# Full 64x64 inverses: products with P and sums on VectorE instead of squaring, queries' factors spread for a whole slab, block inverses scattered from two queues

### Which function is being tuned?

```python
x = x + 0.5 * ffn(layernorm(x))        # complex linear layer, unfolded from factors
x = x + attn(layernorm(x))             # gated delta rule, 16 heads of 64
x = x + 0.5 * ffn(layernorm(x))
# attn, for each head, token after token:
def step(S, inp):
    q_t, k_t, v_t, g_t, b_t = inp
    Sk = einsum('bhkv,bhk->bhv', S, k_t)
    delta = einsum('bhv,bhk->bhkv', v_t, k_t) - einsum('bhv,bhk->bhkv', Sk, k_t)
    S = exp(g_t)[..., None, None] * S + b_t[..., None, None] * delta
    return S, einsum('bhkv,bhk->bhv', S, q_t)
# q, k, v: projection, causal convolution over 4 tokens, k normed, q scaled
```

### Which lines change?

In stage I the transpose of p, its square and the sums by products with an identity are gone. TensorE forms p = m x, then p y, then p b, then p t, one product for each head and step. VectorE adds: b = y + p y, then b + p t into float32, then the scaling. ScalarE copies p (512 columns, not 1024), t = p b, and w. The pipeline has five TensorE steps, not four, and waits less at its start. In stage R the queries' factors are spread by two matmuls of 512 columns for each head pair and slab, not by 16 of 64 columns for each chunk (8 pairs and 8 chunks each way), in other PSUM banks. The scatter of unit 0's transposes is issued by ScalarE at the end of its stage R; the other three scatters stay on the SyncE queue, and each of the four has a semaphore of its own.

```diff
 def pe_prep(e, m, s, sl):
+        for x in range(2):
+            mm = e.matmul(qb, m.c_selb[64:80, i * 128:i * 128 + 128], m.gam[x][64:80, :],
+                          start=(x == 0), stop=(x == 1))
-        for pa in range(8):
-            for x in range(2):
-                mm = e.matmul(m.pp[2 + b][:, pa * 64:pa * 64 + 64], m.c_selb[64:80, pa * 128:pa * 128 + 128],
-                              m.gam[x][64:80, chl * 64:chl * 64 + 64], start=(x == 0), stop=(x == 1))
...
 def pe_inverse(e, m, s, sl):
-    e.wait_ge(s.rA, done(R_A, SLAB * (sl + 1)))
-    e.wait_ge(s.rV, done(R_V, SLAB * (sl + 1)))
...
-                e.wait_ge(s.tL[k // UCH], 256 * (sl + 1))
+                e.wait_ge(s.tL[k // UCH][0], 128 * (sl + 1))
...
-                e.matmul(hs(m.pp[0], h), hm(mt, h), hs(x0, h), start=True, stop=True)
-                mm = e.matmul(hs(m.pp[1], h), hs(x0, h), hm(mt, h), start=True, stop=True)
+                mm = e.matmul(hs(m.pp[0], h), hm(mt, h), hs(x0, h), start=True, stop=True)
...
-                e.matmul(hs(m.pp[2], h), hs(p[:, 512:1024], h), hs(p[:, 0:512], h), start=True, stop=True)
-                e.matmul(hs(m.pp[3], h), m.c_i64d[r0:r0 + 64, :], hs(y0, h), start=True, stop=False)
-                mm = e.matmul(hs(m.pp[3], h), hs(p[:, 0:512], h), hs(y0, h), start=False, stop=True)
+                mm = e.matmul(hs(m.pp[1], h), hs(p, h), hs(y0, h), start=True, stop=True)
...
-                e.matmul(hs(m.pp[4], h), m.c_i64d[r0:r0 + 64, :], hs(pb[:, 512:1024], h),
-                         start=True, stop=False)
-                mm = e.matmul(hs(m.pp[4], h), hs(pb[:, 0:512], h), hs(pb[:, 512:1024], h),
-                              start=False, stop=True)
+                mm = e.matmul(hs(m.pp[2], h), hs(p, h), hs(b, h), start=True, stop=True)
...
+                mm = e.matmul(hs(m.pp[3], h), hs(p, h), hs(x, h), start=True, stop=True)
...
 def dve_inverse(e, m, s, sl):
-            e.tensor_copy(m.ipb[ch % 2][:], m.ps[:, 1024:2048]).then_inc(s.iB, 1)
...
-            e.tensor_mul(gv(m.inv(ch, YB)), gv(m.pp[4]), m.col(ch, 2)).then_inc(s.iY, 1)
+            e.tensor_add(m.ipb[ch % 4][:], m.pp[1], m.inv(ch, YB)).then_inc(s.iB, 1)
...
+            e.tensor_add(m.xs[0][:], m.pp[3], m.ipb[ch % 4][:]).then_inc(s.iQ, 1)
+            e.wait_ge(s.iQ, ch + 1)
+            e.tensor_mul(gv(m.inv(ch, YB)), gv(m.xs[0][:]), m.col(ch, 2)).then_inc(s.iY, 1)
 def act_prep(e, m, s, sl):
+    scatter(e, m, s, sl, 0, 1)
 def act_inverse(e, m, s, sl):
-            e.activation(m.ipp[ch % 2][:], m.ps[:, 0:1024], AF.Copy).then_inc(s.iP, 1)
+            e.activation(m.ipp[ch % 4][:], m.pp[0], AF.Copy).then_inc(s.iP, 1)
...
+            e.activation(m.ipt[ch % 2][:], m.pp[2], AF.Copy).then_inc(s.iS, 1)
...
+def scatter(e, m, s, sl, k, x):
+    u = 2 * sl + k
+    e.wait_ge(s.tD[k], 32 * (sl + 1))
+    e.wait_ge(s.zP, u + 1)
+    for par in range(2):
+        for blk in range(4):
+            p0 = (blk // 2) * 64 + par * 32
+            r0, c0, off = par * 64 + blk * 16, blk * 16, (XB, YB)[x]
+            dst = m.xy[k][r0:r0 + 16, off:off + 2048].rearrange("r (q c) -> r q c", c=64)
+            e.dma_start(out=dst[:, :, c0:c0 + 16],
+                        in_=m.scr_t[u, x, p0:p0 + 32, blk % 2].rearrange("q r c -> r q c")
+                        ).then_inc(s.tL[k][x], 16)
...
 def sp_block_inverses(e, m, s, sl):
     for k in range(2):
         e.wait_ge(s.sV[k], done(S_V, sl + 1))
...
+        scatter(e, m, s, sl, k, 0)
+        if k == 1:
+            scatter(e, m, s, sl, 1, 1)
```

More of the change, by code:

```diff
@@ L128, in __init__ @@
         self.zP = a("inverse_tiles_zeroed_pool")
-        self.tL = [a("block_inverses_loaded%d" % i) for i in range(2)]
+        self.tL = [[a("block_%s_loaded%d" % (x, i)) for x in ("inverses", "transposes")] for i in range(2)]
         self.mo = a("m_off_blocks_pool")
-        self.iT = [a("inverse_%s_pe" % x) for x in "pbyw"]
+        self.iT = [a("inverse_%s_pe" % x) for x in "pbtyw"]
         self.iP = a("inverse_p_copied_act")
-        self.iB = a("inverse_b_copied_dve")
+        self.iB = a("inverse_b_added_dve")
+        self.iS = a("inverse_t_copied_act")
+        self.iQ = a("inverse_y_added_dve")
         self.iY = a("inverse_y_scaled_dve")
@@ L251, in sbuf @@
         self.vtm = [sb("vtm%d" % i, (128, UCH * 512), BF16) for i in range(2)]
-        self.qs = [sb("qs%d" % i, (128, UCH * 512), BF16) for i in range(2)]
+        qs = sb("qs", (128, SLAB * 512), BF16)
+        self.qs = [qs[:, i * UCH * 512:(i + 1) * UCH * 512] for i in range(2)]
+        self.qsall = qs[:].rearrange("p (c g t) -> p c g t", g=8, t=64)
         self.sst = [al("sst%d" % i, (128, 512), BF16, o1, 20576 + i * 1024) for i in range(2)]
@@ L261, in sbuf @@
         self.x2b = [self.x2s] + [al("x2b%d" % i, (128, 8 * 512), BF16, self.xy[i % 2]) for i in range(1, NSLAB)]
-        self.ipp = [al("ipp%d" % i, (128, 1024), BF16, o1, 10240 + i * 2048) for i in range(2)]
-        self.ipb = [al("ipb%d" % i, (128, 1024), BF16, o1, 14336 + i * 2048) for i in range(2)]
+        self.ipp = [al("ipp%d" % i, (128, 512), BF16, o1, 10240 + i * 1024) for i in range(4)]
+        self.ipb = [al("ipb%d" % i, (128, 512), BF16, o1, 14336 + i * 1024) for i in range(4)]
+        self.ipt = [al("ipt%d" % i, (128, 512), BF16, o1, (18944, 20576)[i]) for i in range(2)]
         self.Sm = sb("Sm", (128, 512))
@@ L537, in pe_prep @@
 def pe_prep(e, m, s, sl):
-    e.wait_ge(s.mA, done(M_A, SLAB * sl + SLAB - 1))
-    e.wait_ge(s.mV, done(M_V, SLAB * sl + SLAB - 1))
+    e.wait_ge(s.mA, done(M_A, SLAB * (sl + 1)))
+    e.wait_ge(s.mV, done(M_V, SLAB * (sl + 1)))
     e.wait_ge(s.gV, done(G_V, sl + 1))
-    for ch in range(SLAB * sl, SLAB * sl + SLAB):
-        chl, b = ch % SLAB, ch % 2
-        if chl >= 2:
+    for i in range(SLAB):
+        ch = SLAB * sl + i
+        kv, qb = m.ppb[6 + i % 2], m.pp[4 + i % 2]
+        if i >= 2:
             e.wait_ge(s.rA, at(R_A, ch - 2, "vt"))
@@ L547, in pe_prep @@
             r0, c0 = 64 * (h % 2), (h // 2) * 64
-            e.transpose(m.ppb[b][r0:r0 + 64, c0:c0 + 64], m.kqs(h, chl, 0), m.c_i64d[r0:r0 + 64, :])
-            v0 = (h // 2) * 512 + chl * 64
-            mm = e.transpose(m.ppb[b][r0:r0 + 64, 512 + c0:512 + c0 + 64],
+            e.transpose(kv[r0:r0 + 64, c0:c0 + 64], m.kqs(h, i, 0), m.c_i64d[r0:r0 + 64, :])
+            v0 = (h // 2) * 512 + i * 64
+            mm = e.transpose(kv[r0:r0 + 64, 512 + c0:512 + c0 + 64],
                              m.vst[r0:r0 + 64, v0:v0 + 64], m.c_i64d[r0:r0 + 64, :])
         mm.then_inc(s.rT, 1)
-        if chl >= 2:
+        if i >= 2:
             e.wait_ge(s.rV, at(R_V, ch - 2, "qs"))
-        for pa in range(8):
-            for x in range(2):
-                mm = e.matmul(m.pp[2 + b][:, pa * 64:pa * 64 + 64], m.c_selb[64:80, pa * 128:pa * 128 + 128],
-                              m.gam[x][64:80, chl * 64:chl * 64 + 64], start=(x == 0), stop=(x == 1))
+        for x in range(2):
+            mm = e.matmul(qb, m.c_selb[64:80, i * 128:i * 128 + 128], m.gam[x][64:80, :],
+                          start=(x == 0), stop=(x == 1))
         mm.then_inc(s.rT, 1)
 def pe_inverse(e, m, s, sl):
-    e.wait_ge(s.mA, done(M_A, SLAB * (sl + 1)))
-    e.wait_ge(s.mV, done(M_V, SLAB * (sl + 1)))
-    e.wait_ge(s.rA, done(R_A, SLAB * (sl + 1)))
-    e.wait_ge(s.rV, done(R_V, SLAB * (sl + 1)))
[L568 to L571, removed]
+    c0, c1 = SLAB * sl, SLAB * (sl + 1)
+    iT = s.iT
+    for k in range(SLAB + 4):
+        ch = c0 + k
+        if ch < c1:
             if k % UCH == 0:
-                e.wait_ge(s.tL[k // UCH], 256 * (sl + 1))
+                e.wait_ge(s.tL[k // UCH][0], 128 * (sl + 1))
             e.wait_ge(s.mo, ch + 1)
@@ L578, in pe_inverse @@
             for h in range(H):
-                e.matmul(hs(m.pp[0], h), hm(mt, h), hs(x0, h), start=True, stop=True)
-                mm = e.matmul(hs(m.pp[1], h), hs(x0, h), hm(mt, h), start=True, stop=True)
+                mm = e.matmul(hs(m.pp[0], h), hm(mt, h), hs(x0, h), start=True, stop=True)
             mm.then_inc(iT[0], 1)
         ch -= 1
-        if 0 <= k - 1 < SLAB:
+        if c0 <= ch < c1:
+            if ch % UCH == 0:
+                e.wait_ge(s.tL[(ch - c0) // UCH][1], 128 * (sl + 1))
@@ L584, in pe_inverse @@
             e.wait_ge(s.iP, ch + 1)
-            if k > 1:
-                e.wait_ge(iB, ch)
-            p, y0 = m.ipp[ch % 2], m.inv(ch, YB)
+            if ch > c0:
+                e.wait_ge(s.iB, ch)
+            p, y0 = m.ipp[ch % 4], m.inv(ch, YB)
             for h in range(H):
-                r0 = 64 * (h % 2)
-                e.matmul(hs(m.pp[2], h), hs(p[:, 512:1024], h), hs(p[:, 0:512], h), start=True, stop=True)
-                e.matmul(hs(m.pp[3], h), m.c_i64d[r0:r0 + 64, :], hs(y0, h), start=True, stop=False)
-                mm = e.matmul(hs(m.pp[3], h), hs(p[:, 0:512], h), hs(y0, h), start=False, stop=True)
```

(107 more changed lines are left out.)

### What did one profiled run look like?

How to read it: one execution, slowest core, us unless ns; L and a number is a source line. 1 busy time by engine, 2 the same in 40 slices (tenths; PEclk the granted TensorE clock), 3 DMA queues, 4 the chain that set the end, 5 groups by cost and what they waited for, 6 DMA issues and landing times.

```text
span 1006.2 us, 29524 instructions; the slowest of 8 cores (987.3 to 1006.2 us)
## 1 busy us (share of the span) xinstructions
PE 737.8 (73%) x11088; PEld 426.6 (42%) x11088; DVE 616.6 (61%) x978; ACT 397.9 (40%) x677; POOL 321.3 (32%) x536
## 2 busy tenths in 40 slices
PE   3683888855376998674778996847799966667776
PEld 3241333322365444244654443437444434664342
DVE  4353654884744898657338887573488866543342
ACT  2253565643233464342334563423245533332221
POOL 3121211422580242427402224274032342821110
PEclk9996998975567998955669999556799985577989
DMA  9877956662230552622125556222265542313652
GB/s 213 123 139 178 271 206 209 107 141 62 32 34 4 159 168 88 188 38 38 14 57 196 169 163 196 51 38 15 86 210 189 165 119 26 38 9 87 199 180 84
DMA packets 154363, 117.89 MB, mean 117 GB/s; under 512 B 111828, under 2 KB 116100, under 8 KB 153062
## 3 DMA queue, kind: packets, MB, share of 16 engines
q1 hardware_dynamic: 152544, 107.24, 38.1%
q0 software_dynamic: 1680, 8.77, 6.8%
HBM read 101.08 MB, written 32.05 MB: 132 GB/s over the span
## 4 chain that ended last, share of the span: by engine, by line
PE 42%; DMA 20%; SPq 16%; issue 8%; DVE 8%; ACT 3%; POOL 2%; DVEq 0%; ACTq 0%; POOLq 0%
PE ps L428 13%; DMA wring<-scr_w 8%; PE ps L373 7%; SPq L1488 7%; DMA scr_r<-R 4%; SPq L1393 3%; PE ps L630 3%; PE ps L525 2%; DMA R<-x 2%; PE ps L532 2%; SPq L1457 2%; DVE xs L890 2%; DVE xtmp L886 1%; DMA rhs<-scr_e 1%; DMA scr_t<-xb 1%
## 5 line engine op out<-in xcount | busy, mean ns | idle before, releaser
L428 PE MATMUL ps<-x2s,wring 128*128 128x512 bf16 x768 | 186.0, 391 | 13.4 <-DMA wring<-scr_w 10.5
L1253 POOL COPY tails<-rawt 128x3 f32<-128x3 f32 x96 | 29.7, 309 | 334.6 <-ACT rawt L1043 334.4
L1043 ACT ACTIVATE rawt<-ps 128x512 f32<-128x512 f32 x96 | 57.2, 596 | 171.1 <-PE ps L428 154.5
L428 PEld LDWEIGHTS ps<-x2s,wring 128*128 128x128 bf16 x768 | 71.9, 100 | 105.6 <-issue 32.0
L784 DVE SCALAR_TENSOR_TENSOR cacc<-rawt,cconvw,cacc 128x512 f32<-128x512 f32 x96 | 75.2, 783 | 27.3 <-ACT cacc L1044 25.8
L630 PE MATMUL ps<-wring,oT 128*128 128x512 bf16 x256 | 67.7, 394 | 25.2 <-DMA wring<-scr_w 23.9
L910 DVE CAST ipb<-ps 128x1024 bf16<-128x1024 f32 x32 | 39.2, 1225 | 74.6 <-PE ps L592 73.2
L786 DVE SCALAR_TENSOR_TENSOR cacc<-rawt,cconvw,cacc 128x512 f32<-128x512 f32 x96 | 75.3, 784 | 10.1
L753 DVE SCALAR_TENSOR_TENSOR R<-ps,R 128x512 f32<-128x512 f32 x64 | 42.9, 685 | 57.9 <-PE ps L375 57.5
L557 PE MATMUL ps<-gam,cselb 16*128 16x64 bf16 x512 | 32.1, 233 | 59.0 <-DVE qs L867 59.0
L1044 ACT ACTIVATE cacc<-ps,cconvb,cconvw 128x512 f32<-128x512 f32 x96 | 74.2, 773 | 0.0
(11 more groups left out here) (136 smaller groups left out, 1817.8 us busy)
## 6 DMA issues: line engine op xcount, KB each, us to landing
wring<-scr_w SPq DMA_DIRECT2D x224, 256.0 KB, 4.0
R<-x SPq DMA_DIRECT2D x16, 512.0 KB, 8.6
scr_r<-R SPq DMA_DIRECT2D x16, 512.0 KB, 6.3
R<-scr_r SPq DMA_DIRECT2D x16, 512.0 KB, 5.3
out<-R SPq DMA_DIRECT2D x16, 512.0 KB, 3.3
scr_x2t<-x2b SPq DMA_DIRECT2D x3, 1024.0 KB, 4.7
x2s<-scr_x2t SPq DMA_DIRECT2D x3, 1024.0 KB, 5.4
scr_w<-wk POOLq DMA_DIRECT2D x4, 512.0 KB, 20.7
```

What stands on the lines that cost most here:

```text
L428: mm = e.matmul(m.pp[tile_bank(sl, n)], slot[:, j * 128:(j + 1) * 128], m.x2s[:, j * 512:(j + 1) * 512], start=(j == 0), stop=(j == 7))
L1043: e.activation(raw[:, 3:515], bank, AF.Copy).then_inc(s.cvA, 1)
```

### How long did it take before?

| what | value |
| --- | --- |
| median of 3 runs | 1010.26 us (1008.79 to 1034.78) |
| profiled execution, its own time | 1007.74 us |
| its span, slowest core | 1006.2 us |
| spans of the 8 cores | 987.3 to 1006.2 us |
| TensorE matmul busy | 737.8 us (73%) |
| VectorE busy | 616.6 us (61%) |
| ScalarE busy | 397.9 us (40%) |
| GpSimd busy | 321.3 us (32%) |
| mean granted TensorE clock, that core | 0.803 of full speed |

### What was predicted before the run?

It took each slab to be bound by GpSimd's block inverses and scatter, then four pipeline chunks and the drain. About 10 us from the pipeline, 10 to 11 with the scatter, made 40 us over four slabs: 970 us, range 953 to 989.

### Did it help?

New time over old: 0.9686, so faster.

The kernel after takes 978.38 us (median of 4 runs, 968.89 to 979.99) where the kernel before takes 1009.52 us in the same comparison (median of 4, 1005.58 to 1034.78). The ratio is 0.9686, 95% interval 0.9636 to 0.9737: 3.1% faster, about 32 us by the ratio (27 to 37 us). In a later comparison it took 976.45 us, ratio 0.9699 (0.9672 to 0.9726). Medians are over all executions and ratios over undisturbed ones, so a ratio is not exactly the quotient of the medians.

What follows compares the result with a forecast made beforehand.

Steps and rivals of the forecast that it cites:

- The forecast, 970 us (953 to 989), faster: Whole kernel: likeliest 970 us, range 953 to 989; chance of faster by over 2% 0.88, within 2% 0.10, slower 0.02.
- A chunk falls from 4.5 to 2.6 us: Inverse pipeline, stage I: TensorE's 80 products at 2.1 us, VectorE's three operations at 2.1 us, with waits 2.6 us.
- waits between: Inverse pipeline: the unitemised waits included in the expected 2.6 us a chunk, beside TensorE's and VectorE's 2.1 us each.
- 14 to 15 us from the last transfer to the end of the stage, where 25.5 stood: End of stage I: about 8 us of remaining starts plus 6 us of drain, a gain of about 10 us a slab.
- The remaining starts of chunks: Stage I after the last transfer: starting the chunks still to come takes about 8 us.
- The drain of five steps: End of the inverse pipeline: emptying its five steps takes 6 us.
- Four slabs like slab 1: All four slabs: a gain of 10 to 11 us each, less a little for unit 0's late start, 40 us together.
- the sum: Per slab: about 10 us from the pipeline, with the scatter 10 to 11 us gained.
- The second queue gains 1.3 us a slab and costs nothing, since unit 0 has slack: Scatter: moving eight transfers to ScalarE removes the dump's 1.3 us wait; their issue before its first copy counted as free.
- The factors bring little: Queries' factors, stage R: their matmuls keep the same number of columns and bring little.
- The way to a slower kernel, 1014 us: Stage I: late ScalarE transfers, VectorE and drain hold a chunk at 4.5 us; each slab loses one step; no separate chance.

Runs made afterwards that it cites:

- the repeated run: The kernel after run again with nothing changed, beside the kernel with the new products alone: 976.45 us, ratio to before 0.9699 (0.9672 to 0.9726).

### Why was the prediction right, and where it was not?

The main cause of the gain is the number of instructions that stage I gives TensorE: 80 products and 80 weight loads a chunk, where 128 and 128 stood. In the stretch of the old pipeline that was read, TensorE was busy 8.2 of 12.3 us and stood still for the other 4.0 us without waiting for any engine or transfer of data, in the middle of its products; each time it went on 1.3 to 1.5 us after the end of a 16 KB packet of its instructions, and these came about 4.3 us apart, one for each chunk. With three of the new products issued twice, and so 128 a chunk, the kernel took 1014.12 us (ratio to before 1.0058), the whole gain gone, although TensorE ran that stretch at full clock and was idle for 4.7 of 12.0 us; with the same three products twice as wide, and no instruction more, it took 982.26 us. That the number of instructions is the cause is shown by this pair; that their delivery is what holds TensorE is read from the places where it stands still.

- **The forecast, 970 us (953 to 989), faster.** Measured 978.38 us, ratio 0.9686. Direction and range hold; the gain is 31 us between the medians, not 40.
- **A chunk falls from 4.5 to 2.6 us.** The step holds in its outcome: means over all cores and slabs are 3.8 and 2.4 us. Its reason was incomplete. The prediction priced TensorE by its busy time, 3.3 us for 128 products and 2.1 for 80, and left the rest of the 4.5 us as "waits between"; had busy time alone counted, 128 products at full clock would have taken 2.3 us (7.09 us for 388), but they took 4.0. The rest was the delivery of instructions. That 80 products have little of this rest left is luck as far as the prediction goes, for no term of it stood for it. The 4.5 us were also one gap of one slab, and above the mean.
- **14 to 15 us from the last transfer to the end of the stage, where 25.5 stood.** In the same slab and core it is 15.3 us, but by luck, for two misses cancel. The remaining starts of chunks were to take 8 us and took 5.3 (from 476.8 us to the last copy of p at 482.07): unit 1's first products need only half of its transfers, and two of its four chunks had started before the last one landed. The drain of five steps was to take 6 us and took 9.6 (from there to 491.67; 10.3 in the mean over cores and slabs, where the drain of four steps took 10.6 before). Nearly all of the gain behind the transfers is thus in the starts.
- **Four slabs like slab 1: the step that was mis-sized.** From GpSimd's end to the last copy of w, slab 1 of the core that was read took 41.6 us; the mean over the slabs and cores is 39.7 us. After, the mean is 31.0, very near the 31 that the sum implies. So stages M to I gave 34.6 us over four slabs and not 40. The slowest core's time fell by a little less again, 31 us; the mean of the cores' spans fell by 37 us in one profiled pair (998.8 to 961.5), and in the repeated run the cores lie between 943.5 us, at a mean clock of 0.806, and 975.1 us, at 0.786. What sets that spread was not followed up.
- **The second queue gains 1.3 us a slab and costs nothing, since unit 0 has slack: wrong.** The dump does go out at once, but the wait that this saves was 0.9 us in the mean before, and it was down to 0.2 us with one queue too. And ScalarE issues its eight transfers, about 0.5 us each, in front of its first copy of p, and unit 0's transposes land late; in slab 1 the chain of waits of the kernel after runs through them. With the whole scatter back on one queue the first b came 4.9 us earlier after GpSimd's end, and the kernel took 972.17 us (ratio 0.9607): the second queue costs 3.7 us in the four slabs, 0.9 us a slab, while the total times alone do not settle its price. The slack is real and takes most of the delay, as the fifth b comes only 0.7 us earlier with one queue; counting no cost at all was the mistake.
- **The factors bring little.** Right: 512-column products fill the same columns, and putting them and the start of stage I back changed the four slabs by 1.9 us.
- **The way to a slower kernel, 1014 us: ScalarE's transfers late, and a chunk still at 4.5 us.** Half of it happened, ScalarE's late transfers; the other half, a chunk held at 4.5 us by VectorE and the drain, did not. VectorE's three operations take 2.1 us and fit in the chunk.

### What carries over to other kernels?

Where TensorE runs 64x64 products back to back, count instructions and not only columns: each product brings a weight load here. Look for idle stretches put down to "issue" in the middle of a run of products, each ended shortly after a packet of the instruction queue. Then fewer products gain; making three of five twice as wide cost only 4 us here, and the full clock gained nothing. Transfers issued by an engine stand in front of its next operation; before moving them off one queue, look at what that engine must do next. Price a change from the mean of all its repetitions, not from the one that was looked at.

### What was not expected of the hardware?

TensorE's instructions came as packets of 16 KB, 4.0 to 4.5 us apart in the stretches of small products shown here, whether the granted clock was 0.78 (before, 4.2 to 4.5 us) or 1.00 (products issued twice, 4.0 and 4.2 us; wide products, 4.4 us). In 12.3 us of the kernel before TensorE took 725 instructions, and in 12.0 us of the one with doubled products 771, with three packets of 256 in each: about 60 a microsecond. The kernel after took 490 (247 products, 243 loads) in 6.5 us with two packets, 4.0 us apart, and 0.2 us of "issue" in this stretch:

```profile
478.00:484.50 6.50, 6.16 (x247) 5.78 (x243) 5.93 (x10) 4.96 (x9) 0.00 (x0) 0.75 0.02 5
```

That is 75 a microsecond, more than the 64 that two packets 4.0 us apart bring, so it lives partly on a stock; TensorE is busy for 6.16 and VectorE for 5.93 of the 6.5 us, and both are near their end. The Trainium skill's page "Runtime: NRT & Kernel Launch", section "Instruction fetch mechanics", says that the store of an engine is refilled in blocks of 16 KiB, 256 instructions, which the packets here agree with. It also says that the fetch is hidden, because instructions are dispatched slower than they are fetched; here the measurement decides otherwise: 4.0 us of 12.3 in the kernel before, and 4.7 of 12.0 with doubled products, were TensorE idle with no releaser. That a packet ends 1.3 to 1.5 us before TensorE resumes is seen. Why it takes that long and why the packets do not come closer together is open. 4 us is no fixed distance: elsewhere in the kernel before two packets stood 3.3 us apart.
